# A GRU step in an expert kernel: the candidate's sum moved into its scan, state halves spaced by eight columns

## What was changed

The candidate's transpose writes into groups of four elements (high part, bias, low part, input share), and the scan over 64 elements adds all four, with factors 0, 1, 1 and r; the reduce is gone, and the bias is laid down once. The halves of the state lie in groups of eight columns, at 4 and 5, instead of four. The copy of the high half no longer waits for the second scan, only for the first; a semaphore (h_new) takes the second scan's place in the chain.

```diff
--- before.py
+++ after.py
@@ -28,6 +28,8 @@
 GIB = G3 * N
 LORA_SCALE = 32.0 / RANK
 
+
+GROUP = 4
 AS, WS = 16.0, 64.0
 PS = AS * WS
 
@@ -199,13 +201,13 @@
         bh = sb("bh", [P, G3], F32)
         b1s = sb("b1s", [P, E, 2, K], F32)
         hh = sb("hh", [P, K * B, 2], F32)
-        hs = sb("hs", [P, 2 * K * B + 2 * B, 2], F16)
-        hs_early = sb("hs_early", [P, 2 * K * B + 2 * B, 2], F16)
-        xt = sb("xt", [P, G3, 64], F32)
+        hs = sb("hs", [P, K * B, 8], F16)
+        hs_early = sb("hs_early", [P, K * B, 8], F16)
+        xt = sb("xt", [P, 2 * K, 64], F32)
+        xt_n = sb("xt_n", [P, 4, K * B, GROUP], F32)
         pre = sb("pre", [P, 2 * K, B], F32)
-        rz = sb("rz", [P, 2 * K * B, 2], F32)
-        seq_n = sb("seq_n", [P, K * B, 2], F32)
-        na = sb("na", [P, K * B, 2], F32)
+        rz = sb("rz", [P, 2 * K * B, GROUP], F32)
+        na = sb("na", [P, K * B, GROUP], F32)
         omz = sb("omz", [P, K * B, 2], F32)
         seq_h = sb("seq_h", [P, K * B, 2], F32)
         lg = sb("lg", [P, B, E], F32)
@@ -249,7 +251,7 @@
                       "p (a b n) -> p a b n", a=2, b=2)]
         spare_rows = hxs[:, FB % 2].rearrange("p a k b t -> p (a k b t)")
         ring_b = [brow[:, 0], brow[:, 1], spare_rows[:, 0:2 * D], spare_rows[:, 2 * D:4 * D]]
-        h_in = na[:, 0:K * B // 2].rearrange("p a o -> p (a o)")
+        h_in = na[:, :, :].rearrange("p a o -> p (a o)")[:, 0:K * B]
 
 
         x1_f = x1[:, :, :, :].rearrange("p k b t -> p (k b t)")
@@ -300,14 +302,17 @@
         p_count = bank_l[1][:, 2 * B * E:(2 * B + 1) * E]
         p_gw = bank_l[1][:, 2 * P:2 * P + B * K * E].rearrange("p (b k e) -> p b k e", b=B, k=K)
         h = hh[:, :, 1:2].rearrange("p (k b) o -> p k (b o)", b=B)
-        hs_cols, early_cols = (v[:, :, :].rearrange("p c s -> p (c s)") for v in (hs, hs_early))
-        hs_new = hs[:, 0:2 * K * B].rearrange("p (g o) s -> p s g o", o=2)[:, :, :, 1]
+        hs_cols, early_cols = (v[:, :, :].rearrange("p g i -> p (g i)") for v in (hs, hs_early))
+        hs_new = hs[:, :, :].rearrange("p g i -> p i g")[:, 4:6]
         hs_hi, hs_lo = hs_new[:, 0], hs_new[:, 1]
-        early_scan = hs_early[:, 0:2 * K * B, 0]
-        early_hi = hs_early[:, 0:2 * K * B].rearrange("p (g o) s -> p s g o", o=2)[:, 0, :, 1]
-        ext = xt[:, :, 5:8 * B:8]
+        early_scan = early_cols.rearrange("p (c s) -> p s c", s=4)[:, 0]
+        early_hi = hs_early[:, :, 4]
+        ext = xt[:, :, 9:16 * B:16]
         rows = xt[:, :, :].rearrange("p m (c o) -> p m c o", o=2)[:, :, :, 0]
-        terms = xt[:, :, 0:8 * B].rearrange("p m (b i) -> p m b i", i=8)[:, :, :, 4:7]
+        terms = xt[:, :, :].rearrange("p m (b i) -> p m b i", i=16)[:, :, :, 8:11]
+        rows_n = xt_n[:, :, :, 0:3:2].rearrange("p q g s -> p g q s")
+        seq_n = xt_n[:, 2]
+        r_new, z_new, n_new = rz[:, :, GROUP - 1:GROUP], rz[:, K * B:, GROUP - 1:GROUP], na[:, :, GROUP - 1:GROUP]
         pairs = {n: v[:, :, :].rearrange("p a o -> p (a o)") for n, v in
                  (("r", rz[:, 0:K * B]), ("seq_n", seq_n), ("na", na), ("omz", omz), ("seq_h", seq_h), ("hh", hh))}
 
@@ -315,7 +320,7 @@
         names = """
             const_in bias_in b2_in mix_zero l0_in x_in grid_in block_in row_stored zeroed
             setup_dve zero_set const_set warm wih_hi whh_hi b2_hi b1_mm b1_hi l0_hi wih_split whh_split b1_split b2_split l0_split moe_lo moe_hi
-            h_hi h_ready gates_mm now_in rz_pre n_pre rz_done n_done gru_chain h_kept
+            h_hi h_new h_ready gates_mm now_in rz_pre n_pre rz_done n_done gru_chain h_kept
             x_hi x_split gi_mm gi_done grid_chain grid_a grid_r grid_hi
             gmt_mm gmt_out gw_mm gw_hi gw_split
             low_mm top_diff top_prob route_chain axw_done axt_mm mix_done mix_mm mix_out ax_hi ax_lo l0_mm x1_done x1_hi x1_lo
@@ -337,7 +342,7 @@
         whh_in = [sem(f"whh_in_{gate}") for gate in "rzn"]
 
         block = ctx.enter_context(nc.Block())
-        GRU_CHAIN = 5
+        GRU_CHAIN = 3
         def part_of(w, q):
 
             return w.rearrange("p (k n) -> p k n", k=K)[:, :, q * D:(q + 1) * D]
@@ -578,20 +583,20 @@
                 for k in range(K):
                     for j in range(K):
                         at = j * 3 * P
-                        mm(bank_g[0][32 * j:32 * j + 32, 0:2 * P], early_cols[:, 4 * B * k:4 * B * k + 32],
+                        mm(bank_g[0][32 * j:32 * j + 32, 0:2 * P], early_cols[:, 8 * B * k:8 * B * (k + 1)],
                            whh[:, 1, k, at:at + 2 * P], start=(k == 0), stop=False)
                 pe.wait_ge(S["h_ready"], t + 1)
                 for k in range(K):
                     for j in range(K):
                         at = j * 3 * P
-                        i = mm(bank_g[0][32 * j:32 * j + 32, 0:2 * P], hs_cols[:, 4 * B * k:4 * B * k + 32],
+                        i = mm(bank_g[0][32 * j:32 * j + 32, 0:2 * P], hs_cols[:, 8 * B * k:8 * B * (k + 1)],
                                whh[:, 0, k, at:at + 2 * P], start=False, stop=(k == K - 1))
                 i.then_inc(S["gates_mm"], 1)
                 for k in range(K):
                     for w in range(2):
                         for j in range(K):
                             at = j * 3 * P + 2 * P
-                            i = mm(bank_g[1][32 * j:32 * j + 32, 0:P], hs_cols[:, 4 * B * k:4 * B * k + 32],
+                            i = mm(bank_g[1][32 * j:32 * j + 32, 0:P], hs_cols[:, 8 * B * k:8 * B * (k + 1)],
                                    whh[:, w, k, at:at + P],
                                    start=(k == 0 and w == 0), stop=(k == K - 1 and w == 1))
                 i.then_inc(S["gates_mm"], 1)
@@ -883,18 +888,18 @@
 
                 act.wait_ge(S["n_pre"], t)
                 now = gi[:, col // TB, :, :, col % TB:col % TB + 1]
-                run(ext[:, 0:2 * K].unsqueeze(3), now[:, 0:2 * K], ACT.Copy)
-                run(seq_n[:, :, 1:2].rearrange("p (k b) o -> p k b o", b=B), now[:, 2 * K:], ACT.Copy
+                run(ext.unsqueeze(3), now[:, 0:2 * K], ACT.Copy)
+                run(seq_n[:, :, GROUP - 1:GROUP].rearrange("p (k b) o -> p k b o", b=B), now[:, 2 * K:], ACT.Copy
                     ).then_inc(S["now_in"], 1)
 
             def gru_rz(t):
                 act.wait_ge(S["rz_pre"], t + 1)
-                run(rz[:, :, 1:2].rearrange("p a o -> p (a o)"), pre[:, :, :].rearrange("p m b -> p (m b)"),
+                run(r_new.rearrange("p a o -> p (a o)"), pre[:, :, :].rearrange("p m b -> p (m b)"),
                     ACT.Sigmoid, scale=1 / PS).then_inc(S["rz_done"], 1)
 
             def gru_n(t):
                 act.wait_ge(S["n_pre"], t + 1)
-                run(seq_h[:, :, 0:1], na[:, :, 1:2], ACT.Tanh, scale=1 / PS).then_inc(S["n_done"], 1)
+                run(seq_h[:, :, 0:1], n_new, ACT.Tanh, scale=1 / PS).then_inc(S["n_done"], 1)
 
             def gru(t, col):
                 gru_rz(t)
@@ -1145,25 +1150,26 @@
                     dve.wait_ge(S["gru_chain"], t * GRU_CHAIN + n[0])
 
                 dve.wait_ge(S["gates_mm"], t * 2 + 1)
-                link(V.transpose(rows[:, 0:2 * K], bank_g[0][:, 0:2 * P].rearrange("p (m c) -> p m c", c=32)))
+                link(V.transpose(rows, bank_g[0][:, 0:2 * P].rearrange("p (m c) -> p m c", c=32)))
                 dve.wait_ge(S["now_in"], t + 1)
-                V.tensor_reduce(pre[:, :, :], terms[:, 0:2 * K], AX, ALU.add).then_inc(S["rz_pre"], 1)
+                V.tensor_reduce(pre[:, :, :], terms, AX, ALU.add).then_inc(S["rz_pre"], 1)
                 dve.wait_ge(S["gates_mm"], t * 2 + 2)
-                link(V.transpose(rows[:, 2 * K:], bank_g[1][:, 0:P].rearrange("p (m c) -> p m c", c=32)))
-                link(V.tensor_reduce(seq_n[:, :, 0:1].rearrange("p (k b) o -> p k (b o)", b=B), terms[:, 2 * K:],
-                                     AX, ALU.add))
+                link(V.transpose(rows_n, bank_g[1][:, 0:P].rearrange("p (g q s) -> p g q s", q=4, s=2)))
                 dve.wait_ge(S["rz_done"], t + 1)
                 V.tensor_tensor_scan(pairs["na"], pairs["r"], pairs["seq_n"], 0.0, ALU.mult, ALU.add
                                      ).then_inc(S["n_pre"], 1)
 
-                tt_(seq_h[:, :, 1:2], rz[:, K * B:, 1:2], hh[:, :, 1:2], ALU.mult)
-                link(ts_(omz[:, :, 1:2], rz[:, K * B:, 1:2], -AS, AS, ALU.mult, ALU.add))
+                tt_(seq_h[:, :, 1:2], z_new, hh[:, :, 1:2], ALU.mult)
+                link(ts_(omz[:, :, 1:2], z_new, -AS, AS, ALU.mult, ALU.add))
                 dve.wait_ge(S["n_done"], t + 1)
                 V.tensor_tensor_scan(early_scan, pairs["omz"], pairs["seq_h"], 0.0, ALU.mult, ALU.add
                                      ).then_inc(S["h_hi"], 1)
-                link(V.tensor_tensor_scan(pairs["hh"], pairs["omz"], pairs["seq_h"], 0.0, ALU.mult, ALU.add))
+                V.tensor_tensor_scan(pairs["hh"], pairs["omz"], pairs["seq_h"], 0.0, ALU.mult, ALU.add
```

(7 more changed lines are left out.)

## The program it belongs to

```python
gi = x @ W_ih + b_ih
gh = h @ W_hh + b_hh
r = sigmoid(i_r + h_r)
z = sigmoid(i_z + h_z)
n = tanh(i_n + r * h_n)
h_new = (1.0 - z) * n + z * h
```

## The kernel as it stood

| | |
|---|---|
| time, median of 3 | 1917.95 us (1916.1 to 1917.98) |
| the profiled execution | 1916.69 us |
| its span | 1914.9 us |
| TensorE busy | 1705.6 us (89%) |
| VectorE busy | 1378.1 us (72%) |
| ScalarE busy | 764.4 us (40%) |
| GpSimd busy | 312.7 us (16%) |
| chain that ended last | PE 49%, DVE 36%, ACT 7%, issue 6% |

### Its profile

The page is one execution under the profiler, slowest core; times in us unless marked ns, Lnnn a source line. Parts: engine busy times, 40 slices in busy tenths (PEclk is TensorE's granted clock), DMA queues, the critical chain, the costliest instruction groups (busy, mean ns, idle before and its releaser), DMA issues.

```text
span 1914.9 us, 90635 instructions
## 1 busy us (share of the span) xinstructions
PE 1705.6 (89%) x38754; PEld 1097.7 (57%) x38754; DVE 1378.1 (72%) x6318; ACT 764.4 (40%) x2706; POOL 312.7 (16%) x592
## 2 busy tenths in 40 slices
PE   6888888878889999988899999988899999988995
PEld 5666666655555565555555555555555666554442
DVE  6888888887877777777777777777777777763222
ACT  5555566543333343332333434332333343323332
POOL 2222222221211011121211111121211111021001
PEclk9999999999999999999999999999999999999997
DMA  7445344345225464426135556334145454259993
GB/s 251 156 158 199 126 165 181 152 181 177 88 104 202 161 260 159 158 84 211 59 129 186 213 191 221 109 107 162 58 178 185 178 212 175 95 171 371 377 342 88
DMA packets 113220, 334.25 MB, mean 175 GB/s; under 512 B 41880, under 2 KB 42032, under 8 KB 100400
## 3 DMA queue, kind: packets, MB, share of 16 engines
q1 hardware_dynamic: 107696, 311.68, 45.0%
q0 software_dynamic: 5120, 16.78, 2.7%
HBM read 263.09 MB, written 65.31 MB: 171 GB/s over the span
## 4 chain that ended last, share of the span: by engine, by line
PE 49%; DVE 36%; ACT 7%; issue 6%; DMA 1%; DVEq 0%; SPq 0%; POOL 0%; ACTq 0%
PE bank_g L581 15%; PE bank L748 11%; PE bank_g L587 11%; DVE xt L1148 9%; DVE pre L1150 5%; DVE na L1156 5%; DVE xt L1152 5%; ACT seq_h L880 5%; DVE seq_n L1153 4%; DVE hs_early L1162 4%; PE bank_g L594 3%; PE bank L619 2%; PE bank L744 2%; PE bank L765 2%; DVE wih L1366 1%
## 5 line engine op out<-in xcount | busy, mean ns | idle before, releaser
L1459 POOL COPY hxs<-hs 128x32 f16<-128x32 f16 x512 | 236.0, 461 | 1372.4 <-DVE hs L1167 1372.2
L581 PE MATMUL bank_g<-whh,hs_early 128*32 128x256 f16 x8192 | 318.5, 275 | 153.1 <-DVE hs_early L1162 140.5
L880 ACT ACTIVATE rz<-pre 128x32 f32<-128x32 f32 x512 | 119.2, 233 | 732.2 <-DVE pre L1150 731.3
L581 PEld LDWEIGHTS bank_g<-whh,hs_early 128*32 128x32 f16 x8192 | 172.6, 96 | 350.5 <-DVE hs_early L1162 343.1
L1148 DVE STREAM_TRANSPOSE xt<-bank_g 128x256 f32<-128x256 f32 x512 | 230.5, 450 | 181.2 <-PE bank_g L587 174.4
L594 PE MATMUL bank_g<-whh,hs 128*32 128x128 f16 x16384 | 320.1, 219 | 6.8 <-issue 6.7
L587 PE MATMUL bank_g<-whh,hs 128*32 128x256 f16 x8192 | 313.9, 273 | 1.3 <-issue 0.8
L748 PE MATMUL bank<-wm,wih 128*128 128x512 f16 x1272 | 308.5, 381 | 4.7 <-ACT wih L880 2.5
L594 PEld LDWEIGHTS bank_g<-whh,hs 128*32 128x32 f16 x16384 | 282.4, 97 | 10.2 <-issue 8.5
L880 ACT ACTIVATE seq_h<-na 128x16 f32<-128x16 f32 x512 | 111.7, 218 | 257.4 <-DVE na L1156 257.4
L587 PEld LDWEIGHTS bank_g<-whh,hs 128*32 128x32 f16 x8192 | 182.8, 96 | 45.6 <-DVE hs L1167 3.7
(11 more groups left out here) (183 smaller groups left out, 1951.2 us busy)
## 6 DMA issues: line engine op xcount, KB each, us to landing
wm<-moe_split SPq DMA_DIRECT2D x53, 1536.0 KB
wm<-moe_split SPq DMA_DIRECT2D x53, 1024.0 KB, 6.3
wm<-moe_split SPq DMA_DIRECT2D x53, 512.0 KB
wm<-in_w_moe SPq DMA_DIRECT2D x16, 1536.0 KB, 6.6
moe_split<-wm SPq DMA_DIRECT2D x16, 1536.0 KB, 6.5
y_rows<-wih SPq DMA_DIRECT2D x60, 256.0 KB, 4.0
wih<-x_rows SPq DMA_DIRECT2D x58, 256.0 KB, 7.9
xr<-in_x SPq DMA_DIRECT2D x16, 512.0 KB, 7.0
```

The lines of the kernel that those rows point to most:

```text
L581: mm(bank_g[0][32 * j:32 * j + 32, 0:2 * P], early_cols[:, 4 * B * k:4 * B * k + 32], whh[:, 1, k, at:at + 2 * P], start=(k == 0), stop=False)
L880: return nc.scalar.activation(dst, src, func, **kw)
L1459: Q.tensor_copy(hxs[:, par, :, :, :, col].rearrange("p s k b -> p s (k b)"), hs_new).then_inc(S["h_kept"], 1)
```

## A guess before measuring

The prediction took the 512 recurrent steps to bound the kernel: 0.14 us gained less 0.065 given back, net 0.07 a step; 490 x 0.07 is 34 us, giving 1884 us, range 1868 to 1906.

## On the chip

About level: a run takes 0.41% less time than it did.

The changed kernel takes 1909.94 us, the kernel before 1917.95: a ratio of 0.9959 with a 95% interval of 0.9947 to 0.997. That is 8 us, or 0.4%, where 34 us were forecast.

What follows compares the result with a forecast made beforehand.

Steps and rivals of the forecast that it cites:

- The chain of the step: The 512 recurrent steps bound the kernel; their loop repeats every 3.20 us, in the opening stretch and beside the experts' work.
- The scan would start 0.14 us earlier: Between sigmoid and tanh: without the reduce the candidate's scan waits for the sigmoid, starting near 303.12 instead of 303.26 us.
- The candidate's scan, over 64 elements for 32: Between sigmoid and tanh: the longer scan, at about 2 ns an element, gives back 0.065 us a step.
- Net 0.07 us a step: Gain of each step's loop between sigmoid and tanh: 0.14 us earlier start less 0.065 us of longer scan.
- The earlier copy of the high half: Before the second matmul pass: worth nothing, as high-weight matmuls already follow the early ones after 0.44 us, their own spacing.
- TensorE can take up the gain beside the experts: TensorE follows beside the experts, except in twenty or so steps with eight matmuls; if it can't, about 1904 us.
- a room of 160 ns: Beside the experts, in steps with seven expert matmuls: TensorE alone could go some 0.16 us faster.
- The transpose's scattered output: Candidate's transpose takes twice its 0.31 us, scan starts at 303.33: 0.14 us a step slower, near 1985; slower 0.06.

## Review

### Why the direction was right and the size wrong

The main cause: taking the reduce out left the candidate's scan waiting for the sigmoid, as forecast, but the layout that allows it, groups of four fp32 elements and so 16 bytes from one result to the next, made the sigmoid itself slower, from 233 to 260 ns, and the tanh that reads the scan from 218 to 231. With the scan's own extra length the step falls from 3.202 to 3.189 us, by 13 ns and not by the 70 that were forecast. 13 ns over 511 steps are 7 us, and the kernel went from 1917.95 to 1909.94. That the scan would wait for the sigmoid was right; the step that failed is the size of its gain, 0.14 us forecast and 0.103 measured, as the price of the new layout on the sigmoid was left out, and the tanh's with it.

Point by point:

- **The chain of the step bounds the kernel.** Right. The median step is the same in the opening stretch, where TensorE stands idle some 0.6 us before the early matmuls, and beside the experts (3.20 us before, 3.19 after), and it moved with each operation on the chain that a run altered, up and down.
- **The scan would start 0.14 us earlier, as it would wait for the sigmoid and no longer for the reduce.** The wait was right, the size was where the forecast failed: the scan started 0.103 us earlier. The sum took the sigmoid's 233 ns over from the old layout; with results 16 bytes apart it takes 26 ns longer in the median, and the scan now waits for it (86.5 us of idle time in front of the scan, where no wait for the sigmoid was listed). The remaining 11 ns are a rounded handover: from the end of ScalarE's operation to the scan that waits for it, it is 100 or 101 ns in the medians of both kernels, and the forecast had read 0.09 from rows with two decimals. The spacing as the cause is shown by the kernel before with nothing but r, z and the sums spread to 16 bytes: sigmoid 260, tanh 230 ns. That the sigmoid was what ate the gain is shown by splitting it, r first: r's sigmoid takes 231 ns, the step 3.157 us and the kernel 1894.09, a further 16 us.
- **The candidate's scan, over 64 elements for 32, gives 0.065 us back.** Right in size: 225 to 292 ns, and 68 ns more from the scan's start to the tanh's.
- **Net 0.07 us a step.** Wrong, at 0.013 us, by the gain above and by two terms that were put at nothing: the tanh reads its input 16 bytes apart and delays the early scan by 12 ns, and the early scan writes its halves 8 bytes apart instead of 4 and takes 233 ns for 227. The early scan's 6 ns were not isolated: every kernel with the groups of eight columns has 233, and every one with groups of four 227. Of the 58 ns that are missing in the sum over the legs of a step, 26 are the sigmoid, 12 the tanh, 11 the handover, 6 the early scan, and 3 the candidate's scan.
- **The earlier copy of the high half is worth nothing, as the second pass of matmuls follows the first after 0.44 us in any case.** Wrong in this kernel, though the reason holds for the kernel before: there the earlier copy alone left the step at 3.203 us and those 0.44 us as they were. But the groups of eight columns lengthened the subtraction that follows the copy and makes the low half, from 189 to 224 ns with the copy at its old place. With the copy put back behind the second scan the matmuls wait for the low half, the step is 3.207 us and the kernel takes 1920.51, a ratio to the kernel before of 1.0015 (1.0003 to 1.0027). The copy is what keeps the change faster at all: it buys back a cost that the same change makes.
- **TensorE can take up the gain beside the experts.** Right, with one kind of step overlooked. With the sigmoid split, r first, the step fell to 3.157 us there as well, 45 ns below the kernel before. For the steps with seven wide matmuls of the experts a room of 160 ns was worked out, and the trace of the kernel before shows 152: from the start of the last of them to the next early matmul it is 461 ns, and 309 at the least in the steps with eight, where TensorE has no gap. But 88 steps carry six wide matmuls and one of two rows; there it is 361 ns, so they had room for 52 ns and not for 70, and 8 ns are left with the split sigmoid.
- **The transpose's scattered output, at twice its time, as the strongest way to slower.** It did not come: 308 ns against 307. The cost of the layout fell on the sigmoid, the tanh and the subtraction instead.

The Trainium skill, on the page "SBUF — State Buffer" in the section "Door 1: The DMA port swizzle", says that consecutive accesses to one 16-byte line of SBUF run at full bandwidth, for which a line needs at least two, and that each step to a new line costs extra. ScalarE's fp32 operands here agree: with two to a line the sigmoid, by its results, took 233 ns and the tanh, by its inputs, 218; with one to a line 260 and 230. That the lines are the reason, no run here shows. The sigmoid's results in fp16, written 8 bytes apart and so two to a line, do not agree: they took 274 ns, and there the measurement decides.

### What to carry to other kernels

Where an operation is taken out of a chain of waits, the next one in line becomes the bound: re-price that one in the new layout, not only the one that goes. A stride can be part of an operation's price on any engine that touches the tile: here the sigmoid paid 27 ns for it and the transpose 1. So list each reader and writer of a tile whose layout changes, on the chain or close to it. When the waiting engine needs only part of a result, giving it that part first can be worth more than the change itself: here the sigmoid of r ahead of that of z took a further 16 us off, where the change had taken 8.

### What the runs showed of the hardware that was not expected

- ScalarE, 32 fp32 results per partition: 233 ns at 8 bytes apart, 260 at 16. Reading 16 fp32 inputs: 218 and 230 ns.
- ScalarE, the same 32 results in fp16 at 8 bytes apart: 274 ns, slower than either, while reading 16 fp16 inputs at 8 bytes apart takes 218 ns like fp32.
- VectorE's subtraction took 189 ns with its fp16 input and results 8 bytes apart and 224 at 16, each right behind the late copy; behind the earlier copy it took 198 and 236. Its scan over 32 elements took 225 ns whether r and the results lay 4 or 8 bytes apart.
- TensorE's second pass of matmuls started 447 ns after the first whether its weights began to load 625, 666 or 700 ns after the early scan, and 455 ns after it when they began at 742.
